# Queue positions and z formed ahead of the shared products, weighted values summed on GpSimd, and the next block's transposition first

### What does this kernel compute?

```python
# attention: 16 heads of 8, a window of 3 tokens looking back and one of 3 looking ahead
x1 = layer_norm(x, g1, b1); q, k, v = x1 @ Wq + bq, x1 @ Wk + bk, x1 @ Wv + bv
prob = softmax(q . k / sqrt(8))              # over the 3 tokens of the window
o = sum over j of prob[j] * v[j]             # out_f, and out_r in the other direction
out = layer_norm(concat(out_f, out_r) @ Wfb + bfb + x1, g2, b2)
x = layernorm(x + gelu(out @ Wo + bo))
# experts
top_scores, sel = top_k(softmax(x @ gate_w.T), 2)
y = (silu(x @ w1s) * (x @ w3s)) @ w2s        # the shared expert
for the two chosen experts e of a token:     # xe = x * score
    y += (silu(xe @ w1[e]) * (xe @ w3[e])) @ w2[e]
return layernorm(x + y)
```

### What was edited?

In a round of the first stage PE's order becomes: queue positions, z, shared products, transposes of the finished rows, transposes of the weighted values. The shared products raise their semaphore one by one, so that ScalarE (ACT) may take the first while the second is under way. The three weighted values are no longer summed by PE's accumulating transposes (twelve in a round): POOL adds the second and the third into the first, each add waiting for the one before it, and PE transposes the sum (four in a round). In the second stage an iteration of PE starts with the transposition of the next block, which stood behind the up products.

```diff
--- before.py
+++ after.py
@@ -362,6 +362,10 @@
         def hub(t):
             return min(t, HUB - 1) + 1 if isinstance(t, int) else t + 1
 
+        def summed(g):
+
+            return W * done(g)
+
         def slot_count(g, rg, each=16):
 
             return (g - rg) * (each // RING) + (each if rg >= 1 else 0) if not isinstance(g, int) or g >= 1 else 0
@@ -484,6 +488,10 @@
                             kv[:, G * rg + j:G * rg + j + G, 1].rearrange("p g (h d) -> p g h d", h=HEADS),
                             prob[:, :, j].unsqueeze(3).to_broadcast([P, G, HEADS, HS]), ALU.mult)
                     ins.then_inc(s_pv, 1)
+                    for j in range(1, W):
+                        apart(pool, summed(g))
+                        pool.wait_ge(s_pv, summed(g) - W + j)
+                        pool.tensor_tensor(pv[:, 0], pv[:, 0], pv[:, j], ALU.add).then_inc(s_pv, 1)
                 g = t - 5
                 if runs(g, 1):
                     rg = (r - 5) % RING
@@ -671,6 +679,7 @@
                 dve.wait_ge(s_sht, done(h, 1))
                 dve.scalar_tensor_tensor(sh_u[:], sh_t[:], 1.0, ps_sa, ALU.add, ALU.mult).then_inc(s_shu, 1)
                 dve.wait_ge(s_shu, done(h, 1))
+                dve.wait_ge(s_shmm, 2 * done(h, 1))
                 dve.scalar_tensor_tensor(sh_hT[:].rearrange("p g d -> p (g d)"), sh_u[:], 0.5, ps_sb,
                                          ALU.mult, ALU.mult).then_inc(s_shid, 1)
 
@@ -689,7 +698,7 @@
 
             def soft_prob(g):
                 dve.wait_ge(s_rden, done(g))
-                wait(dve, s_pv, done(g - 1))
+                wait(dve, s_pv, summed(g - 1) - W + 1)
                 dve.tensor_tensor(prob[:], ex[:], rden[:].unsqueeze(2).to_broadcast([P, G, W, HEADS]),
                                   ALU.mult).then_inc(s_prob, 1)
 
@@ -956,7 +965,7 @@
                     act.activation(gz[:, rg % 2], ps_z[:], ACT.Gelu).then_inc(s_gz, 1)
                 g = t - 8
                 if runs(g, 1):
-                    act.wait_ge(s_shmm, done(g, 1))
+                    act.wait_ge(s_shmm, 2 * done(g, 1) - 1)
                     act.activation(sh_t[:], ps_sa, ACT.Tanh, scale=0.5).then_inc(s_sht, 1)
                 if runs(t - 5, 1):
                     act.preload_act_table_set(EXP_LN)
@@ -985,7 +994,7 @@
                 if runs(g):
 
                     act.wait_ge(s_kvmm, done(g))
-                    wait(act, s_pv, done(g - 3))
+                    wait(act, s_pv, summed(g - 3))
                     at0 = 2 + G * rg
                     if isinstance(g, int) and g == 0:
                         act.activation(kv[:, at0:at0 + 2], ps_kv[:, 0:2], ACT.Identity, scale=mask_l)
@@ -1091,33 +1100,6 @@
                 g, rg = t - 8, (r - 8) % RING
                 if runs(g, 1):
 
-                    if isinstance(g, int) and g == 1:
-                        pe.wait_ge(s_wx, 16)
-                    pe.wait_ge(s_x1T, done(g, 1))
-                    wait(pe, s_kv, done(t - 2))
-                    wait(pe, s_shid, done(g - 1, 1))
-                    turned = x1T[:, rg % 2].rearrange("p g d -> p (g d)")
-                    pe.matmul(ps_sa, wall[:, E, 0], turned, start=True, stop=True)
-                    pe.matmul(ps_sb, wall[:, E, 1], turned, start=True, stop=True).then_inc(s_shmm, 1)
-                g, rg = t - 5, (r - 5) % RING
-                if runs(g, 1):
-
-                    pe.wait_ge(s_yT, done(g, 1))
-                    bias(ps_z[:], 4, D, G)
-                    for i in range(G):
-                        mm = add(ps_z[:, i], yT[:, rg % 2, i], wo, True)
-                    mm.then_inc(s_z, 1)
-                g, rg = t - 7, (r - 7) % RING
-                if runs(g, 1):
-                    pe.wait_ge(s_x1, done(g, 1))
-                    wait(pe, s_xT, done(t - 1))
-                    wait(pe, s_topi, done(g - 1, 1))
-                    for i in range(G):
-                        mm = pe.transpose(ps_t0[:, i], x1g[:, rg, i, 0:D], ident)
-                    mm.then_inc(s_x1t, 1)
-                g, rg = t - 8, (r - 8) % RING
-                if runs(g, 1):
-
                     pe.wait_ge(s_hot, done(g, 1))
                     now, last = hot[:, rg % 2], hot[:, 1 - rg % 2]
                     if isinstance(g, int) and g == 1:
@@ -1132,13 +1114,39 @@
                     for i in range(G - 1):
                         add(ps_pos[:, i + 1:G], ones[:], now[:, i:i + 1].to_broadcast([P, G - 1 - i, PAIRS]), False)
                     add(ps_pos, tri[:], now, True).then_inc(s_pos, 1)
+                g, rg = t - 5, (r - 5) % RING
+                if runs(g, 1):
+
+                    pe.wait_ge(s_yT, done(g, 1))
+                    bias(ps_z[:], 4, D, G)
+                    for i in range(G):
+                        mm = add(ps_z[:, i], yT[:, rg % 2, i], wo, True)
+                    mm.then_inc(s_z, 1)
+                g, rg = t - 8, (r - 8) % RING
+                if runs(g, 1):
+
+                    if isinstance(g, int) and g == 1:
+                        pe.wait_ge(s_wx, 16)
+                    pe.wait_ge(s_x1T, done(g, 1))
+                    wait(pe, s_kv, done(t - 2))
+                    wait(pe, s_shid, done(g - 1, 1))
+                    turned = x1T[:, rg % 2].rearrange("p g d -> p (g d)")
+                    pe.matmul(ps_sa, wall[:, E, 0], turned, start=True, stop=True).then_inc(s_shmm, 1)
+                    pe.matmul(ps_sb, wall[:, E, 1], turned, start=True, stop=True).then_inc(s_shmm, 1)
+                g, rg = t - 7, (r - 7) % RING
+                if runs(g, 1):
+                    pe.wait_ge(s_x1, done(g, 1))
+                    wait(pe, s_xT, done(t - 1))
+                    wait(pe, s_topi, done(g - 1, 1))
+                    for i in range(G):
+                        mm = pe.transpose(ps_t0[:, i], x1g[:, rg, i, 0:D], ident)
+                    mm.then_inc(s_x1t, 1)
                 g, rg = t - 3, (r - 3) % RING
                 if runs(g):
-                    pe.wait_ge(s_pv, done(g))
+                    pe.wait_ge(s_pv, summed(g))
                     wait(pe, s_at, done(g - 1))
                     for i in range(G):
-                        for j in range(W):
-                            mm = turn(ps_t1[:, i], pv[:, j, i], i == 0 and j == 0, j == W - 1)
+                        mm = pe.transpose(ps_t1[:, i], pv[:, 0, i], ident)
                     mm.then_inc(s_atmm, 1)
                 g, rg = t - 1, (r - 1) % RING
                 if runs(g):
@@ -1196,6 +1204,11 @@
             words = {}
 
             def body(t, r):
+                b, rb = t, r
+                if has(b):
+                    pe.wait_ge(s_xs[rb], ring_count(b, rb, RING3, 16))
+                    wait(pe, s_xsT, upto(b - 2))
+                    pe.transpose(ps_x[rb % 2][:, 0], xs[:, rb, 0:D], ident).then_inc(s_xst, 1)
                 b, rb = t - 1, (r - 1) % RING3
                 if has(b) and (r == 0 or rb % BATCH == 0):
                     words[rb // BATCH] = word_of(pe, (t - r) // BATCH - 1 if r == 0 else (t - r) // BATCH + rb // BATCH)
@@ -1206,11 +1219,6 @@
                     wait(pe, s_hid, upto(b - 2))
                     pe.matmul(ps_h[q][:, 0:2], xsT[:, q], up(ea), start=True, stop=True, skip_group_check=True)
                     pe.matmul(ps_h[q][:, 2:4], xsT[:, q], up(eb), start=True, stop=True, skip_group_check=True).then_inc(s_hmm, 1)
-                b, rb = t, r
-                if has(b):
-                    pe.wait_ge(s_xs[rb], ring_count(b, rb, RING3, 16))
-                    wait(pe, s_xsT, upto(b - 2))
-                    pe.transpose(ps_x[rb % 2][:, 0], xs[:, rb, 0:D], ident).then_inc(s_xst, 1)
                 b, rb = t - 3, (r - 3) % RING3
                 if has(b):
                     q = rb % 2
```

### What did one profiled run look like?

One profiled execution on the slowest core, in us unless ns is written; L12 is line 12 of the kernel. 1 busy time (PEld: TensorE's weight loads), 2 busy tenths in 40 slices (PEclk: granted clock), 3 DMA queues, 4 the chain that ended last, 5 costly groups with the idle time before them and its releaser, 6 DMA issues.

```text
span 539.3 us, 11737 instructions
## 1 busy us (share of the span) xinstructions
PE 445.9 (83%) x2710; PEld 345.0 (64%) x2711; DVE 365.8 (68%) x1589; ACT 322.0 (60%) x824; POOL 255.7 (47%) x261
## 2 busy tenths in 40 slices
PE   2678888898888889997876677989989899999940
PEld 0455777686777767876645435767777677777730
DVE  4374787789888888798545722666777677777750
ACT  0445599988888888875767303545545455455510
POOL 2022344326456655466336440456557556566662
PEclk9789999999999999997979787999999999999975
DMA  6321011112221110121112154444332333333100
GB/s 191 119 80 40 21 39 41 41 40 80 80 80 63 64 44 27 57 70 40 41 40 71 59 178 121 135 135 127 96 101 83 96 93 86 98 90 94 49 0 1
DMA packets 28930, 40.56 MB, mean 75 GB/s; under 512 B 5402, under 2 KB 21542, under 8 KB 28762
## 3 DMA queue, kind: packets, MB, share of 16 engines
q1 hardware_dynamic: 21866, 26.43, 16.9%
q0 software_dynamic: 6016, 12.74, 6.7%
q10 hardware_dynamic: 1008, 0.93, 0.5%
HBM read 23.50 MB, written 18.41 MB: 78 GB/s over the span
## 4 chain that ended last, share of the span: by engine, by line
PE 57%; issue 8%; DVE 7%; ACT 7%; SPq 4%; POOL 3%; DMA 1%; POOLq 0%; DVEq 0%; ACTq 0%
PE ps_kv L1207 9%; PE ps_kv L1208 6%; PE ps_y L1045 5%; PE ps_kv L1150 4%; PE ps_z L1045 3%; PE ps_kv L1100 3%; PE ps_z L1166 2%; PE ps_kv L1101 2%; POOL out L511 2%; PE ps_t L1158 2%; PE ps_q L1045 2%; PE ps_y L1221 2%; DVE ln_mv L735 2%; PE ps_y L1220 2%; PE ps_t L1213 2%
## 5 line engine op out<-in xcount | busy, mean ns | idle before, releaser
L511 POOL DMA_INDIRECT out<-xs x92 | 91.6, 996 | 68.3 <-DVE xs L870 46.8
L482 POOL TENSOR_TENSOR pv<-kv,prob 128x512 f32<-128x512 f32 x51 | 53.9, 1083 | 116.4 <-DVE prob L693 116.4
L1014 ACT ACTIVATE xsT<-ps_t 128x128 f32<-128x128 f32 x92 | 25.6, 278 | 104.8 <-PE ps_t L1213 104.8
L471 POOL DMA_INDIRECT queue_dram<-x1g,slot x64 | 62.8, 982 | 26.9 <-issue 17.6
L1207 PE MATMUL ps_kv<-wall,xsT 128*128 x184 | 64.9, 435 | 12.3 <-issue 8.1
L837 DVE SCALAR_TENSOR_TENSOR hid<-ps_kv,xs,silu 128x128 f32<-128x128 f32 x184 | 56.0, 346 | 19.3 <-ACT silu L1021 13.7
L1021 ACT ACTIVATE silu<-ps_kv,xs 128x128 f32<-128x128 f32 x184 | 57.1, 366 | 0.7 <-PE ps_kv L1208 0.7
L1208 PE MATMUL ps_kv<-wall,xsT 128*128 x184 | 55.7, 385 | 0.0
L1207 PEld LDWEIGHTS ps_kv<-wall,xsT 128*128 128x128 f32 x184 | 28.0, 192 | 32.1 <-issue 31.8
L1150 PE MATMUL ps_kv<-packed,xT 128*128 128x256 f32 x136 | 35.0, 403 | 14.8 <-DVE sh_hT L674 13.1
L1150 PEld LDWEIGHTS ps_kv<-packed,xT 128*128 128x128 f32 x136 | 26.0, 201 | 20.7 <-issue 15.0
(11 more groups left out here) (164 smaller groups left out, 1084.6 us busy)
## 6 DMA issues: line engine op xcount, KB each, us to landing
xs<-queue_dram SPq DMA_DIRECT2D x92, 130.0 KB, 2.1
x_both<-in_L_attn_input_feature SPq DMA_DIRECT2D x31, 256.0 KB, 2.8
queue_dram<-pad SPq DMA_DIRECT2D x22, 130.0 KB, 2.0
wall<-in_experts SPq DMA_DIRECT2D x1, 1728.0 KB, 11.1
out<-xs POOLq DMA_INDIRECT x92, 2.3
queue_dram<-x1g,slot POOLq DMA_INDIRECT x64, 2.6
queue_dram<-pad ACTq DMA_DIRECT2D x7, 130.0 KB, 3.0
packed<-in_packed SPq DMA_DIRECT2D x1, 674.5 KB, 4.0
```

What stands on the lines that cost most here:

```text
L471: pool.indirect_dma_start(queue_dram, bass.IndirectOffsetOnAxis(ap=slot[:, rg, i:i + 1], axis=0), x1g[:, rg, i], None).then_inc(s_queue[rg ...
L482: ins = pool.tensor_tensor(pv[:, j].rearrange("p g (h d) -> p g h d", h=HEADS), kv[:, G * rg + j:G * rg + j + G, 1].rearrange("p g (h d) - ...
L511: pool.indirect_dma_start(out_rows, bass.IndirectOffsetOnAxis(ap=xs[:, k, WHERE:WHERE + 1].bitcast(U32), axis=0), xs[:, k, D:2 * D], None, ...
```

### How long did it take before?

| | before |
|---|---|
| median of 3 | 538.86 us |
| the profiled execution's own time | 541.16 us |
| its span | 539.3 us |
| PE busy | 445.9 us (83%) |
| DVE busy | 365.8 us (68%) |
| ACT busy | 322.0 us (60%) |
| POOL busy | 255.7 us (47%) |
| mean granted PE clock | 0.943 of full speed |
| chain that ended last | PE 57%, issue 8%, DVE 7%, ACT 7% |

### Did it help?

Change in run time: +2.3%.

The change made the kernel slower: 551.04 us (median of four executions, 549.87 to 552.23) against 538.39 us, a ratio of 1.0234 with a 95% interval of 1.0204 to 1.0265. The profiled execution took 551.54 us, its span is 549.7 us.

A forecast was written before the change was run, and what follows sets the result against it. POOL's sum was taken to limit the full round at 14.4 us; 538.9 - 10 (full rounds) - 2 (drain) - 4 (blocks) = 523 us, 8 times in 10 between 513 and 533.

The forecast's parts named there:

- The full round: First stage, from one k and v to the next: 15.41 us falls to 14.4 us, with POOL's sum as the limit.
- the positions first alone: First stage: queue positions first on PE removes DVE's 1.62 us wait; that alone leaves a round of about 13.9 us.
- the count of rounds: First stage: the saving was counted over some ten full rounds (10 us) and the draining rounds (perhaps 2 us).
- Ten rounds at 1.0 us: First stage: each of some ten full rounds saves 1.0 us, 10 us in all.
- The drain: Rounds that drain the first stage's pipeline: perhaps 2 us saved.
- The blocks: Second stage: the next block's transposition fills PE's 8.1 us of gaps ahead of the up products, saving 4 us.
- The way to the other side: Adds cost about 2 us beside busy DVE, round 15.6 us or more, blocks gain nothing, 542 us; slower given 0.07.

### Why was the prediction wrong?

The main cause of the measured loss (551.04 us after 538.39) is the sum of the weighted values moved to POOL. With the sum given back to PE and the rest of the change kept, the kernel took 532.54 us, 1.2% less than before; with the sum alone added to the kernel before, it took 563.43 us, 4.8% more.

- **The full round** was forecast at 14.4 us instead of 15.4, with POOL's adds priced at 1.28 us each. The adds took 1.27 us and the round 14.3 us. This term was right as far as it goes. But POOL's sum had no part in the gain: with PE summing in the new order most rounds took 13.7 to 14.3 us, close to the 13.9 us forecast for the positions first alone. PE's new order brought the gain. DVE's wait for the positions, 13.7 us over nine rounds before, is gone from the trace; what the shared products, now released one by one, add to that was not tried apart.
- **The step that failed** is the count of rounds. The forecast added up ten full rounds, in which every step of the pipeline has work, and the rounds that drain it, and put the first seven, in which the pipeline fills, at nothing. There k and v wait for the weighted values alone, so both adds lie on the chain from one k and v to the next, and those rounds took 86.8 us instead of 76.3. With PE summing in just those rounds they took 76.3 us again, and the kernel 536.14 us.
- **The clock was not in the sum.** Eight transposes were taken from PE in each round and put down as a gain of 1 us. They had also kept PE busy. Where PE waits for POOL instead in the first rounds (4.45 us instead of 1.76 in one of them), the granted clock falls to half and k and v take 3.6 us instead of 1.9. With products whose result nobody reads put in front of that wait, the changed kernel took 543.27 us; in its profiled execution, the fastest of eight, 5.6 of the 10.6 us of the first rounds came back, and 4.9 us stayed with the wait for the adds. With POOL's sum alone in the kernel before, the same filling took the time from 563.43 to 544.48 us. The Trainium skill, in "TensorE: Matmul & The Clock Gate", section "HAM oscillation — how this bites in real kernels", describes a kernel whose PE waits for data between groups of products, is throttled, and starts each next group slow. The trace agrees for the round with the wait of 4.45 us, with 0.79 granted over the wait and 0.51 over the products after it.
- **Ten rounds at 1.0 us were not to be had.** From the first full round to the last the change took 138.8 us, before 138.9. Seven of the nine rounds gained, but one held a stop of DVE of 3.9 us at the turn of its loop (18.2 us), and the one after it ran largely at half clock (18.9 us). With PE summing in the new order that stretch took 133.7 us, so about 5 of the 10 us were within reach even with that stop.
- **The drain**, put at 2 us, gave 0.3 us.
- **The blocks**, put at 4 us because the next block's transposition would fill PE's gaps ahead of the up products, gave nothing: with their old order back in the changed kernel the ratio to before was 1.0243 instead of 1.0234. The gaps did shrink, from 8.1 to 5.4 us, but a wait of 6.0 us for ACT's copies of the transposed blocks came up in the same place, the first up products came 2.2 us later, behind the second block's load, and DVE's wait for POOL in every fourth block grew by 11 us.
- **The way to the other side** that I named, adds of 2 us in the full rounds and 542 us, has the right side and the wrong mechanism: the adds took 1.27 us, as forecast.

### What carries over to other kernels?

Work taken from PE is not a gain by itself: if PE then waits for the engine that took the work, its clock may fall, and the products after the wait cost nearly twice as much (3.6 us instead of 1.9 here); look at the granted clock of the stretch before pricing such a move. A change to a pipelined loop has to be priced in the rounds that fill it as well, where another wait ends last. When PE's in-order work is moved, ask which wait on a load or on a slower engine now stands in front of the critical product.

### What did the runs show of the hardware beyond what was expected?

- The clock fell after short waits too. With POOL's sum alone in the kernel before, in its execution of 574.9 us, PE waited 1.20 us ahead of the transposes and 0.94 us ahead of k and v, and k and v took 3.61 us; with five idle products (1.24 us) in front they took 1.97 us. In the changed kernel, where PE waited 0.99 us ahead of the transposes and then went straight on to k and v, the clock stayed up (1.00 granted from 130 to 160 us) and they took 1.97 us too.
- DVE stood still for 3.9 to 4.1 us at the second pass of its loop in all five kernels that form the positions first (the change as it is, with PE summing always or early, with idle products, with the old order of the blocks), and for 0.3 us in the three that form them last (the kernel before, and POOL's sum alone with and without idle products). The trace calls it issue and names no releaser. The DMA queues give a hint: in the 4.0 us ahead of DVE's next instruction the queue that the trace calls "q14 instruction" moves two packets (0.02 MB) in each of the five, and none in the three. DVE's program is also not the same: in the five it holds one wait more in each round, for the second shared product. So DVE may have waited for its own instructions there. No run tries it, nor whether PE's order has a part in it, and the cause stays open.
